# A decoder layer with gated experts: expert layers run on two sequences at once, four experts at a time, with the second expert layer transposed

### What does this kernel compute?

```python
x = layernorm(x + self_attention(x))                       # 16 heads of 16, window 128
x = layernorm(x + cross_attention(x, ctx))                 # 375 keys, only the top 32 scores of a row kept
logits = silu(t @ rw1 + rb1) @ rw2 + rb2                   # t: tokens of x
w = softmax(logits masked to its top 2 of 8)
eh = silu(einsum('td,edh->teh', t, ew1) + eb1)             # 8 experts, 256 -> 512
eo = einsum('teh,ehd->ted', eh, ew2) + eb2                 # 512 -> 256
x = layernorm(x + (t + einsum('te,ted->td', w, eo)))
```

### What was edited?

The first and second expert layers act on a pair of sequences (224 columns) and one half of the experts (four) per iteration: role U starts a half, role V ends it one iteration later. `up` fills half of g2 and half of z for each expert and needs both drained. The second layer is transposed: features are rows, 224 tokens are columns, in bank y. VectorE adds the two halves in `accT`; after the second half TensorE turns the sum back into bank y, from which the last layernorm reads, once per pair. The pipeline has one iteration more.

```diff
+SHARE = NE // 2
+PAIR = 2 * T
...
+FILLS = {
+    "g0": [("A", u) for u in ("qk", "sc0", "sc2", "pt0", "pt2", "pv", "aoT", "k0", "v01")],
+    "g1": [("A", u) for u in ("v", "sc1", "sc3", "pt1", "pt3", "ao", "proj", "k1", "x1T", "q", "v2")],
+    "g2": [("V", "up3"), ("C", "coT"), ("C", "x2T"), ("U", "up0"), ("U", "up1"), ("U", "up2")],
+    "z": [("V", "up3"), ("C", "pv"), ("C", "co"), ("C", "wo"), ("C", "r1"), ("U", "up0"), ("U", "up1"), ("U", "up2")],
+    "y": [("U", "wT"), ("V", "wbcA"), ("V", "wbcB"), ("V", "y"), ("V", "yt"), ("C", "logits")],
+}
...
+class Half(Seq):
+
+
+    def __init__(self, n):
+        super().__init__(n)
+        self.pair, self.first = n // 2, SHARE * (n % 2)
+        self.ends_pair = n % 2 == 1
+        self.slots = slice(2 * (self.pair % 2), 2 * (self.pair % 2) + 2)
...
+def roles(n):
+
+    seq = lambda kind, k: kind(k) if 0 <= k < NB else None
+    return {"A": seq(Seq, n + 1), "B": seq(Seq, n), "C": seq(Seq, n - 1), "D_": seq(Seq, n - 2),
+            "U": seq(Half, n - 2), "V": seq(Half, n - 3)}
...
+    for n in range(-1, NB + 3):
+        iteration(**roles(n))
...
+        gate_bc = sb("gate_bc", [P, SHARE, PAIR])
+        hid = sb("hid", [P, SHARE, HC, PAIR])
+        xo = sb("xo", [T, 2, D])
...
+                if V and V.ends_pair:
+                    sp.wait_ge(xo_ready, V.pair + 1)
+                    sp.dma_start(out[V.n - 1, :, :], xo[:, 0, :]).then_inc(out_done, 16)
+                    is_drained(sp, "y", V, "yt")
+                    sp.dma_start(out[V.n, :, :], xo[:, 1, :]).then_inc(out_done, 16)
...
+            def out_rstd(V):
+
+                pool.wait_ge(out_stats_ready, V.pair + 1)
+                nc.gpsimd.tensor_tensor(out_ve[:, :], out_mv[:, :, 1], eps_col[:, :].to_broadcast([T, 2]), ALU.add)\
+                    .then_inc(out_var_ready, 1)
+                pool.wait_ge(out_var_ready, V.pair + 1)
+                nc.gpsimd.tensor_tensor(out_rs[:, :], out_ve[:, :], minus_half[:, :].to_broadcast([T, 2]), ALU.pow)\
+                    .then_inc(out_rstd_ready, 1)
...
+            def up_out(U, e):
+
                 for c in range(HC):
-                    last = nc.scalar.activation(hid[:, e, c, :], banks[which][0][:, T * c:T * c + T], ACT.Identity, bias=eb1_s[:, e, c:c + 1])
-                last.then_inc(banks[which][3], 1)
-
-            def silu(C, part):
-
-                experts = range(SILU_FIRST) if part == 0 else range(SILU_FIRST, NE)
-                for e in experts[-2:]:
-                    is_drained(act, up_bank(e), C, f"up{e}")
-                cols = hid[:, experts[0]:NE if part else SILU_FIRST, :, :].rearrange("p e c t -> p (e c t)")
+                    which, col = ("g2", "z")[c // 2], PAIR * (c % 2)
+                    if c % 2 == 0:
+                        is_filled(act, which, U, f"up{e}")
+                    last = nc.scalar.activation(hid[:, e, c, :], banks[which][0][:, col:col + PAIR], ACT.Identity,
+                                                bias=eb1_s[:, U.first + e, c:c + 1])
+                    if c % 2:
+                        last.then_inc(banks[which][2], 1)
+
+            def silu(U, part):
+
+                first = SHARE // 2 * part
+                for which in ("g2", "z"):
+                    is_drained(act, which, U, f"up{first + 1}")
+                cols = hid[:, first:first + SHARE // 2, :, :].rearrange("p e c t -> p (e c t)")
                 nc.scalar.activation(cols, cols, ACT.Silu).then_inc(silu_h, 1)
...
-                        if C:
-                            up_out(C, 2)
+                        if U:
+                            act.wait_ge(w_ffn_in, W_FFN_IN)
+                            up_out(U, 0)
                         if A:
                             evacuate("g1", A, "x1T", [(x1T[:, :, :], two(g1))])
-                        if C:
-                            up_out(C, 3)
+                        if U:
+                            up_out(U, 1)
...
+            def combine(V):
+
+                is_filled(dve, "y", V, "y")
+                y = y_ps[:, 0:DC * PAIR].rearrange("p (c t) -> p c t", c=DC)
+                if V.ends_pair:
+                    nc.vector.tensor_tensor(accT[:, :, :], accT[:, :, :], y, ALU.add).then_inc(y_drained, 1)
+                else:
+                    nc.vector.scalar_tensor_tensor(accT[:, :, :], x2T[:, :, V.slots, :].rearrange("p c n t -> p c (n t)"), 2.0, y,
+                                                   ALU.mult, ALU.add).then_inc(y_drained, 1)
+
+            def out_stats(V):
+
+                is_filled(dve, "y", V, "yt")
+                for i in range(2):
+                    link(nc.vector.bn_stats(out_st[:, i, :], y_ps[0:T, D * i:D * i + D]))
+                    last = nc.vector.bn_aggr(out_mv[:, i, :], out_st[:, i, :])
+                last.then_inc(out_stats_ready, 1)
+
+            def out_norm(V):
+
+                dve.wait_ge(out_rstd_ready, V.pair + 1)
+                wait(dve, out_done, 32 * V.pair)
+                for i in range(2):
+                    nc.vector.tensor_scalar(xo[:, i, :], y_ps[0:T, D * i:D * i + D], out_mv[:, i, 0:1], out_rs[:, i:i + 1],
+                                            ALU.subtract, ALU.mult).then_inc(y_drained if i else xo_ready, 1)
...
-                        if at == (4, 0) and D_:
-                            wait(dve, out_done, D_.at(16, 0))
-                            residual_stats(2, "y", D_, "y", x2[D_.par], xo, times=2.0)
+                        if at == (4, 0) and V:
+                            combine(V)
...
+                        if at == (5, 1) and V and V.ends_pair:
+                            out_stats(V)
+                        if at == (5, 3) and V and V.ends_pair:
+                            out_norm(V)
...
+            def up(U, e):
+
+                may_fill(pe, "g2", U, f"up{e}")
+                may_fill(pe, "z", U, f"up{e}")
                 for c in range(HC):
-                    last = mm(banks[which][0][:, T * c:T * c + T], [(ew1_s[:, e, d, chunk(c)], x2T[:, d, :]) for d in range(DC)])
-                last.then_inc(banks[which][2], 1)
-
-            def down(D_, experts):
-                for e in experts:
-                    pe.wait_ge(gated, D_.at(NE, e + 1))
-                    for c in range(HC):
-                        last = nc.tensor.matmul(y_ps[0:T, 0:D], hid[:, e, c, :], ew2_s[:, e, c, :], start=False,
-                                                stop=(e == NE - 1 and c == HC - 1))
-                if NE - 1 in experts:
+                    which, col = ("g2", "z")[c // 2], PAIR * (c % 2)
+                    last = mm(banks[which][0][:, col:col + PAIR],
+                              [(ew1_s[:, U.first + e, d, chunk(c)], x2T[:, d, U.slots, :].rearrange("p n t -> p (n t)"))
+                               for d in range(DC)])
+                    if c % 2:
...
+            def down(V, e):
+
+                if e == 0:
+                    may_fill(pe, "y", V, "y")
+                    nc.tensor.matmul(y_ps[:, 0:DC * PAIR], pick(NE), partsT[:, :, :].rearrange("p n t -> p (n t)"),
+                                     start=True, stop=False)
+                    if not V.ends_pair:
+                        for d in range(DC):
+                            nc.tensor.matmul(y_ps[:, PAIR * d:PAIR * d + PAIR], eb2_s[:, chunk(d)],
+                                             gateT[:, :, :].rearrange("p n t -> p (n t)"), start=False, stop=False)
+                pe.wait_ge(gated, V.at(SHARE, e + 1))
+                for c in range(HC):
+                    for d in range(DC):
+                        last = nc.tensor.matmul(y_ps[:, PAIR * d:PAIR * d + PAIR], ew2_s[:, V.first + e, c, chunk(d)],
+                                                hid[:, e, c, :], start=False,
+                                                stop=(e == SHARE - 1 and c == HC - 1 and d == DC - 1))
+                if e == SHARE - 1:
                     last.then_inc(y_filled, 1)
+
+            def out_back(V):
+
+                may_fill(pe, "y", V, "yt")
+                for i in range(2):
+                    for d in range(DC):
+                        last = nc.tensor.transpose(y_ps[0:T, D * i + P * d:D * i + P * d + P], accT[:, d, T * i:T * i + T],
+                                                   ident[:, :])
+                last.then_inc(y_filled, 1)
...
-                        if D_:
-                            up(D_, 7)
-                            up(D_, 6)
+                        if V:
+                            up(V, 3)
...
-                        if C:
-                            up(C, 1)
...
-                        if C:
-                            up(C, 3)
+                        if U:
+                            up(U, 1)
...
+                    if s == 6 and U:
+                        up(U, 2)
...
-                        if D_:
-
-                            may_fill(pe, "y", D_, "y")
```

(131 more changed lines are left out.)

140 lines of the change are left out of this document (55 added, 85 removed).

### Where does the old version spend its time?

How to read it: one execution, slowest core, us unless ns; L and a number is a source line. 1 busy time by engine, 2 the same in 40 slices (tenths; PEclk the granted TensorE clock), 3 DMA queues, 4 the chain that set the end, 5 groups by cost and what they waited for, 6 DMA issues and landing times.

```text
span 1156.6 us, 25043 instructions
## 1 busy us (share of the span) xinstructions
PE 1064.4 (92%) x8580; PEld 851.0 (74%) x8580; DVE 1025.6 (89%) x3156; ACT 798.6 (69%) x1983; POOL 514.6 (44%) x774
## 2 busy tenths in 40 slices
PE   5677699999999999999999999999999999989797
PEld 4445487877878787877778787877777787777685
DVE  1699999999999999999999999999999999999310
ACT  3344587786968777686968778686868778685632
POOL 2224236363544536353544537354544536344323
PEclk8869699999999999999999999999999999999799
DMA  3070000000000000000000000000000000000000
GB/s 111 22 297 17 1 23 2 26 2 13 16 5 23 1 27 1 27 1 14 15 5 23 2 26 1 17 12 13 16 1 27 1 27 2 6 1 5 1 5 4
DMA packets 11789, 24.26 MB, mean 21 GB/s; under 512 B 2216, under 2 KB 8336, under 8 KB 11408
## 3 DMA queue, kind: packets, MB, share of 16 engines
q1 hardware_dynamic: 11216, 14.26, 4.4%
q10 hardware_dynamic: 448, 8.41, 1.7%
HBM read 20.83 MB, written 1.84 MB: 20 GB/s over the span
## 4 chain that ended last, share of the span: by engine, by line
DVE 45%; PE 39%; issue 11%; ACT 4%; DMA 0%; DVEq 0%; POOL 0%; POOLq 0%; SPq 0%; ACTq 0%
DVE topn L669 17%; DVE left L677 17%; PE y_ps L861 12%; PE z_ps L782 6%; PE g L782 6%; PE s_ps L782 4%; PE t_ps L847 4%; DVE top L663 3%; DVE left L673 2%; PE g L833 2%; DVE nmax_self L687 2%; PE g L875 1%; PE g L798 1%; ACT e_left L441 1%; DVE gate L730 1%
## 5 line engine op out<-in xcount | busy, mean ns | idle before, releaser
L677 DVE MATCH_REPLACE8 left<-topn,left 128x375 f32<-128x375 f32 x672 | 353.3, 533 | 0.0
L669 DVE MAX8 topn<-left 128x8 f32<-128x375 f32 x672 | 344.4, 540 | 3.8
L345 POOL TENSOR_TENSOR e_all<-e_all,e_left 128x375 f32<-128x375 f32 x224 | 216.4, 988 | 96.0 <-ACT e_left L441 95.9
L861 PE MATMUL y_ps<-ew_s,hid 128*112 128x256 f32 x1024 | 238.6, 382 | 0.0
L861 PEld LDWEIGHTS y_ps<-ew_s,hid 128*112 128x112 f32 x1024 | 175.7, 178 | 39.2 <-issue 5.2
L424 ACT ACTIVATE pT<-t_ps 125x384 f32<-125x384 f32 x224 | 113.1, 505 | 104.5 <-PE t_ps L847 102.7
L847 PEld LDWEIGHTS t_ps<-ident,e_all 128*125 128x125 f32 x672 | 98.1, 194 | 83.9 <-issue 70.3
L847 PE MATMUL t_ps<-ident,e_all 128*125 128x128 f32 x672 | 127.5, 300 | 25.8 <-ACT pT L424 17.7
L364 POOL TENSOR_TENSOR hid<-hid,gate_bc 128x448 f32<-128x448 f32 x128 | 141.3, 1137 | 13.1 <-ACT gate_bc L424 13.1
L338 POOL TENSOR_TENSOR nmax<-top,minus_one 128x2 f32<-128x2 f32 x112 | 21.4, 191 | 269.0 <-DVE top L663 267.4
L782 PE MATMUL z_ps<-x2T,ew_s 128*128 128x112 f32 x1024 | 132.2, 285 | 4.7 <-ACT hid L476 4.7
(11 more groups left out here) (131 smaller groups left out, 1479.5 us busy)
## 6 DMA issues: line engine op xcount, KB each, us to landing
ew_s<-in_ew ACTq DMA_DIRECT2D x2, 4096.0 KB
ctxT_s<-in_ctxT SPq DMA_DIRECT2D x16, 375.0 KB, 3.1
x0T<-in_xT SPq DMA_DIRECT2D x16, 112.0 KB, 2.2
x<-in_x SPq DMA_DIRECT2D x16, 112.0 KB, 2.0
out_x<-xo SPq DMA_DIRECT2D x16, 112.0 KB, 1.9
wqkv_s<-in_wqkv SPq DMA_DIRECT2D x1, 512.0 KB, 4.2
wqkv_s<-in_wqkv SPq DMA_DIRECT2D x1, 256.0 KB, 4.4
wproj_s<-in_wproj SPq DMA_DIRECT2D x1, 256.0 KB, 3.0
```

Source lines behind the costliest of these rows:

```text
L345: nc.gpsimd.tensor_tensor(e_all[p][:, j, :], e_all[p][:, j, :], e_left[:, j, :], ALU.subtract)\
L669: found[j] = step(nc.vector.max(topn[:, j, :], left[p][:, j, :]))
L677: ins = nc.vector.match_replace(left[p][:, j, :], topn[:, j, :], left[p][:, j, :], LOWEST)
L861: last = nc.tensor.matmul(y_ps[0:T, 0:D], hid[:, e, c, :], ew2_s[:, e, c, :], start=False, stop=(e == NE - 1 and c == HC - 1))
```

### How long did it take before?

| what | value |
|---|---|
| measured time, median of 3 (lowest, highest) | 1161.02 us (1154.77, 1162.39) |
| profiled execution, its own time | 1158.68 us |
| span in the profile | 1156.6 us |
| PE (TensorE matmul) busy | 1064.4 us, 92% |
| DVE (VectorE) busy | 1025.6 us, 89% |
| ACT (ScalarE) busy | 798.6 us, 69% |
| POOL (GpSimd) busy | 514.6 us, 44% |
| chain that ended last, by engine | DVE 45%, PE 39%, issue 11%, ACT 4% |

### What was expected?

VectorE (busy 195.75 of 200 us) was taken to set the pace, with TensorE nearly full at 195.02. The terms 1161 - 5 + 3 + 10 + 35 were summed to about 1203 us; predicted 1202 us, range 1180 to 1220.

### What happened to the run time?

The edit cost 5.8% of the run time.

The changed kernel took 1229.64 us (median of 5, 1221.44 to 1231.39) against 1159.95 us before: the ratio is 1.058, with a 95% interval of 1.055 to 1.061. It is slower by about 70 us; 41 us had been forecast. The profiled execution, 1221.44 us with a span of 1219.6 us, is the fastest of the five, so its rows explain 63.0 of the 70 us (1219.6 - 1156.6).

The account below looks back on a forecast made before the run.

Parts of the forecast that it names:

- A new wait ahead of the scores of the last stage: Second `up` of a half, ahead of the next scores, needs both banks drained by ScalarE: VectorE stalls 8 to 16 us.
- VectorE sets the pace, and a lighter TensorE gives about 5 us: Steady state: TensorE saves 2 to 3 us an iteration, but VectorE waits for scores only 6.2 us in 800.
- VectorE's own work grows by 3 us: Residual sum on VectorE: 421 ns becomes 614 ns over 128 x 448, about 3 us in sixteen iterations.
- The drain grows by 35 us: After the last search the last pair runs its two halves one after the other, uncovered: 32 to 40 us more.
- the end of the last search at 1072 us: Start of the drain: after the last search at 1072 us nothing covers the experts.

### Why was the prediction wrong?

**Main cause.** The change turned eight pieces of each expert layer into four twice as wide, and those of the first layer need two PSUM banks at once. TensorE could no longer put them into its short waits for ScalarE. It idled there, ran late with the scores that it hands to VectorE, and VectorE, which sets the pace, waited: 57.2 us for scores over the kernel, against 18.8 us before. Cutting the first layer alone back into pieces of half an expert left VectorE's 1.2 us of waiting in stage 4 of an iteration and ended that in stage 6; cutting the second alone did the reverse. Cutting both back, at the old places and with the rest of the change kept, took the time from 1229.64 to 1178.79 us and the waits for scores to 21.8 us. The last top-32 search then ended at 1070.2 us, against 1113.5 us in the fastest execution as changed and 1079.75 us before. The added half of the drain, the work behind the last search, is the other part: leaving out the last four experts of the last pair took 32.6 us off.

Point by point:

- *A new wait ahead of the scores of the last stage, 0.5 to 1 us an iteration, about 10 us in all.* This is the step that failed, by its size. The wait came where it was forecast and for the reason given: TensorE waited there 0.9 us for ScalarE to drain the banks, and VectorE 2.20 and 0.56 us in turn, 1.38 us on average. But it was one of three. VectorE also waited 1.2 us in stage 4 of every iteration, behind two wide experts of the second layer, and 1.3 us in stage 1 of some, behind products that ran at half clock (0.50). Waits for scores rose by 38 us over the kernel instead of 10. The prediction followed one dependency and did not ask what had filled TensorE's other gaps: before, a piece of the second layer lay behind the transpose of `x2`, the input of the expert layers, and two pieces of the first layer around the next transpose.
- *VectorE sets the pace, and a lighter TensorE gives about 5 us.* The pace is right; the gain did not come as changed. TensorE's work fell by about 1.5 us an iteration (1064.4 to 1040.0 us over the kernel, where 2 to 3 us an iteration were forecast), but its listed waits rose from 19.1 to 72.1 us in 800 us. The gain needs the narrow pieces: with them the last search ended 9.6 us earlier than before.
- *VectorE's own work grows by 3 us.* The term was right: the residual sums took 9.8 us instead of 6.7 us. VectorE's busy time still fell by 3.3 us, mostly because the scaling of the gates took 3.7 us instead of 9.9 us; why it did is not shown.
- *The drain grows by 35 us.* The mechanism was right and the size close: 29.2 us in the trace, 32.6 us by the run without the last half, whose drain was 76.8 us against 76.9 us before. (The prediction put the end of the last search at 1072 us; it was 1079.75 us. The sum does not use it.)

The forecast's terms, 1161 - 5 + 3 + 10 + 35, add up to 1204 us and not 1203. With the measured wait in place of the forecast one and without the 5 us of gain, they would have been 1161 + 3 + 38 + 35 = 1237 us, within 8 us of the measured time.

**What it was not.** It was not only the place ahead of the scores. With the second expert of a half in the first layer moved behind the scores, waits for scores fell by 18 us and waits for the router's logits rose by 27 us; the kernel took 1242.51 us. With all wide products moved it took 1256.40 us. Nor was it mainly the clock. With five unused products put into a wait of TensorE, the granted clock was 1.00 over 410 us, and an iteration there still took 67.8 us, against 68.0 us as changed and 65.4 us before. And with both layers in narrow pieces the time came back at a granted clock of 0.97 from 600 to 800 us, where the changed kernel had 0.98.

The Trainium skill, in "Perfetto Trace Analysis", section "Optimization Strategy", says that consistent bubbles, the same gap repeating on the engine that should be saturated, can mean that there isn't enough SBUF or PSUM for the next tile. By that rule the repeated gap on TensorE points at the banks. The trace agrees in the pattern: the gap of 1.6 us behind the transpose of `x2` came 12 times in 800 us. It also shows another reason for this one gap, since the piece that closed it, of the second layer, needs no further bank.

**What stays open.** The narrow pieces change the width, the places and the number of banks together. Which of the three matters most was not tried. That the waits for ScalarE were filled again goes with the gain but is not its measure: with only the first layer in narrow pieces the gap behind the transpose of `x2` stayed, and the kernel still went down to 1195.07 us. Nor was a kernel with narrow pieces and a shorter drain tried: with both layers narrow the drain still took 106.8 us (1177.0 - 1070.2).

### What carries over to other kernels?

Where two engines are nearly full and each waits for the other through a third, look at what fills the short waits of each before making its work fewer and wider: less busy time can mean more waiting. Count every place at which the pace-setting engine takes a result from the changed engine, not only the nearest one, and if moving work moves the wait to another result, cut the pieces instead. Price the drain by itself: a pipeline that groups two items pays for the last group uncovered.

### What did the runs show of the hardware?

TensorE's granted clock fell to half for short times in the steady part of the changed kernel. From 200 to 1000 us TensorE was busy 727.3 us there, and its longest listed wait was 1.6 us. In the stretch below (us in it; PE, PEld, DVE, ACT and POOL busy; granted clock; DMA share; GB/s), in which TensorE waited 1.41 us for ScalarE, the mean granted clock was 0.70; from 639 to 641 us it was 0.50, the lower of the two levels, 1.2 GHz.

```profile
637.00:641.00 4.00, 2.67 (x14) 2.70 (x14) 3.97 (x13) 4.00 (x13) 0.32 (x2) 0.70 0.00 0
```

The query and key products that began in it took 3.42 us, against 1.94 us in the iteration before. In that other iteration TensorE had waited the same 1.41 us, and the products ran at a granted clock of 1.00, so the wait alone does not tell when the clock falls. Putting five unused products into the wait did not keep the clock up over the whole kernel either: from 205 to 615 us its mean was 1.00, and from 615 to 800 us 0.94.
